# A scan with feed-forward work on one core: coupling matmuls in two parts, outputs sent singly, the tail in another order

**Profile.** One profiled execution on the slowest core, in us unless ns is written; L12 is line 12 of the kernel. 1 busy time (PEld: TensorE's weight loads), 2 busy tenths in 40 slices (PEclk: granted clock), 3 DMA queues, 4 the chain that ended last, 5 costly groups with the idle time before them and its releaser, 6 DMA issues.

```text
span 330.3 us, 8848 instructions
## 1 busy us (share of the span) xinstructions
PE 282.8 (86%) x2711; PEld 157.8 (48%) x2711; DVE 254.7 (77%) x1116; ACT 223.0 (68%) x1031; POOL 142.9 (43%) x364
## 2 busy tenths in 40 slices
PE   2335489949899899999999999999999998999992
PEld 1223244525455455556545655555555554554441
DVE  1787889998799777878887779777977796775541
ACT  5889989895757667776775767776776675752220
POOL 3565645463345455555544535454554453510000
PEclk9999999987999999999999999999999999999999
DMA  5999851722422461333143123611444233323532
GB/s 154 249 245 253 275 174 33 152 41 67 50 47 62 85 78 23 79 66 68 32 81 66 35 57 72 83 35 34 80 77 55 34 77 69 65 43 69 100 64 48
DMA packets 83347, 28.68 MB, mean 87 GB/s; under 512 B 76866, under 2 KB 82788, under 8 KB 83300
## 3 DMA queue, kind: packets, MB, share of 16 engines
q1 hardware_dynamic: 83300, 28.13, 42.4%
HBM read 12.39 MB, written 1.05 MB: 41 GB/s over the span
## 4 chain that ended last, share of the span: by engine, by line
PE 43%; DVE 23%; DMA 10%; ACT 9%; issue 7%; SPq 4%; POOL 2%; DVEq 0%; ACTq 0%; POOLq 0%
PE ps_gate L946 11%; PE ps_up L946 11%; PE ps_out L981 9%; DMA hidT<-hid 9%; DVE ps_up L849 6%; PE ps_out L983 5%; DVE hid L859 3%; SPq L493 2%; DVE y L764 2%; DVE ps_cube L736 2%; DMA stage_g<-in_L_ffn_w_gate_dram 1%; PE ps_scan L938 1%; POOL th_lo L540 1%; ACT wg_hi L664 1%; DVE base L756 1%
## 5 line engine op out<-in xcount | busy, mean ns | idle before, releaser
L981 PE MATMUL ps_out<-wd,hidT 128*128 128x512 f16 x224 | 79.6, 384 | 8.7 <-DMA hidT<-hid 7.9
L540 POOL TENSOR_TENSOR th_lo<-th,th_hi 128x64 f16<-128x64 f32 x128 | 43.5, 340 | 98.3 <-ACT th L625 97.7
L849 DVE SCALAR_TENSOR_TENSOR ps_up<-ps_up,comb,silu 128x96 f32<-128x96 f32 (+2 forms) x288 | 72.6, 305 | 8.8 <-PE ps_up L946 8.6
L983 PE MATMUL ps_out<-wd,hidT 128*128 128x256 f16 x224 | 61.7, 275 | 0.0
L624 ACT ACTIVATE th_hi<-y 128x64 f16<-128x64 f32 x96 | 24.6, 256 | 53.6 <-DVE y L764 52.3
L933 PE MATMUL ps_scan<-th_hi,coup_hi 128*128 128x32 f16 x256 | 44.1, 181 | 16.0 <-ACT th_hi L624 14.4
L938 PE MATMUL ps_scan<-th_lo,coup_hi 128*128 128x32 f16 x256 | 42.9, 181 | 13.2 <-POOL th_lo L540 12.7
L934 PE MATMUL ps_scan<-th_hi,coup_hi 128*128 128x32 f16 x256 | 43.2, 178 | 0.0
L935 PE MATMUL ps_scan<-th_hi,coup_lo 128*128 128x32 f16 x256 | 43.2, 178 | 0.0
L936 PE MATMUL ps_scan<-th_hi,coup_lo 128*128 128x32 f16 x256 | 43.2, 178 | 0.0
L946 PE MATMUL ps_gate<-wg_hi,tok_hi 128*128 128x512 f16 x112 | 43.1, 385 | 0.1
(11 more groups left out here) (106 smaller groups left out, 715.7 us busy)
## 6 DMA issues: line engine op xcount, KB each, us to landing
stage_g<-in_L_ffn_w_gate_dram SPq DMA_DIRECT2D x8, 384.0 KB, 6.2
stage_u<-in_L_ffn_w_up_dram SPq DMA_DIRECT2D x8, 384.0 KB, 6.5
stage_d<-in_L_ffn_w_down_dram SPq DMA_DIRECT2D x4, 768.0 KB, 6.4
out_dram<-x_tok SPq DMA_DIRECT2D x32, 32.0 KB, 1.8
x_tok<-in_x_dram SPq DMA_DIRECT2D x4, 224.0 KB, 6.2
hidT<-hid SPq DMA_TRANSPOSE x56, 3.1
stage_g<-in_L_ffn_ws_gate_dram SPq DMA_DIRECT2D x2, 256.0 KB, 5.5
stage_u<-in_L_ffn_ws_up_dram SPq DMA_DIRECT2D x2, 256.0 KB, 3.1
```

The costliest lines, as they stand in the source:

```text
L540: tt(th_lo[:, :, :], th[:, :, :], th_hi[:, :, :], sub).then_inc(th_lo_ok, 1)
L849: last = stt(out=up_bank(n)[:, a:b], in0=up_bank(n)[:, a:b], scalar=CSCALE if e is None else comb[:, f % 2, e:e + 1], in1=silu_slot(n)[:, ...
L981: mm(ps_out[:, :], hidT[:, g, i, :], wd[:, tile, :, :].rearrange("p a h -> p (a h)"), start=(g == 0 and i == 0), stop=False, skip_group_ch ...
L983: last = mm(ps_out[:, H:2 * H], hidT[:, g, GT + i, :], wd[:, tile, 0, :], start=False, stop=final, skip_group_check=True)
```

**Timings so far.**

| | us |
|---|---|
| median of 3 runs | 330.42 (329.92 to 330.56) |
| the profiled execution, its own time | 332.04 |
| its span in the profile | 330.3 |
| TensorE matmuls busy (share of the span) | 282.8 (86%) |
| VectorE busy | 254.7 (77%) |
| ScalarE busy | 223.0 (68%) |
| GpSimd busy | 142.9 (43%) |
| mean granted TensorE clock | 0.99 of full speed |

**Reference program.**

```python
def _derivative(q, p, drive, coupling, bias):
    i_couple = jnp.tanh(q) @ coupling.T
    dq = q - q ** 3 / 3.0 - p + drive + i_couple + bias
    dp = EPSILON * (q + ALPHA - BETA * p)
    return (dq, dp)
...
(_, _), q_trace = jax.lax.scan(scan_fn, (q0, p0), drive)     # four derivatives in each of 32 steps
...
shared = silu(x @ ws_gate) * (x @ ws_up) @ ws_down            # x: 1024 tokens of 256
logits = x @ router_w                                         # top 4 of 32 experts -> combine
g = einsum('th,ehi->eti', x, w_gate)
u = einsum('th,ehi->eti', x, w_up)
routed = einsum('eti,te,eih->th', silu(g) * u, combine, w_down)
return x_in + shared + routed
```

**Modification.** The matmuls of a stage with the tanh's high half (eight) come first for both halves of the outputs, and those with its low half (four) after them, with the wait for the low half between. A fifth list of items, ONPE2, holds feed-forward matmuls that stand between the two. The bank of `ps_scan` is cleared once in a stage rather than for each half of the outputs. The four outputs of a chunk are put on the queue one after each of the next transposes; those that are left follow at the end. In the stages after the scan the down matmuls get another age (TAIL_DOWN_AGE) in the plan's order. On GpSimd the first of two differences moves into a function of its own. The constants of the plan are new, among them squares and couplings by stage kind and eight stage lengths for four; seven pieces of the weights are split wholly on VectorE where there were five. TH_ON_VECTOR is 0, so the branches under it do nothing.

```diff
--- before
+++ after
@@ -260,9 +260,9 @@
         def plan():
             length = [LENGTHS[min(T // STG, len(LENGTHS) - 1)] + LENGTH_BY_K[T % 4] for T in range(NC * STG)]
             length += [2.0] * (2 * STG)
-            stages = [([], [], [], []) for _ in length]
+            stages = [([], [], [], [], []) for _ in length]
             sync = []
-            EARLY, LATE, ONACT, ONPE = range(4)
+            EARLY, LATE, ONACT, ONPE, ONPE2 = range(5)
             clock = {"vector": 0.0, "scalar": 0.0, "tensor": 0.0}
             done = {}
             FAR = 1.0e9
@@ -309,7 +309,7 @@
                             ready = max(ready, end_of("finish", f - 1, 1))
                         if f == 0:
                             ready = max([ready] + [end_of("lo", p) for p in range(split_for_tile(g * GT + i))])
-                        out.append((n + DOWN_AGE, 0.324, ready, ("down", f, g, i)))
+                        out.append((n + (TAIL_DOWN_AGE if tail[0] else DOWN_AGE), 0.324, ready, ("down", f, g, i)))
                 elif engine == "scalar":
                     p = nxt["hi"]
                     while p in ON_VECTOR:
@@ -413,6 +413,7 @@
                 c, i, k = T // STG, T % STG, T % 4
                 stage = stages[T]
                 scan = T < NC * STG
+                tail[:] = [not scan]
                 if 1 <= c <= NC and i == 0:
                     ready_f[c - 1] = t + 1.6
                 for link, at in enumerate(ROUTE_AT):
@@ -422,13 +423,15 @@
                         if link == LINKS - 1:
                             comb_f[c - 1] = t + 1.0
                 if scan:
-                    fill("vector", stage[EARLY], t + (0.40, 0.14, 0.14, 0.65)[k], t + SQUARE_AT, SPARE[0])
-                    clock["vector"] = max(clock["vector"], t + SQUARE_AT) + 0.42
+                    fill("vector", stage[EARLY], t + (0.40, 0.14, 0.14, 0.65)[k], t + (TH_AT if T < TH_ON_VECTOR else SQUARES[k]), SPARE[0])
+                    clock["vector"] = max(clock["vector"], t + SQUARES[k]) + 0.42
                     free = t + (1.43, 1.14, 0.99, 1.40)[k]
                     fill("scalar", stage[ONACT], free, t + span + 0.26, SPARE[1])
-                    fill("vector", stage[LATE], t + SQUARE_AT + 0.42, t + span, SPARE[2])
-                    fill("tensor", stage[ONPE], t + 1.1, t + span + COUPLE_AT, SPARE[3])
-                    clock["tensor"] = max(clock["tensor"], t + span + COUPLE_AT) + 0.31
+                    fill("vector", stage[LATE], t + SQUARES[k] + 0.42, t + span, SPARE[2])
+                    fill("tensor", stage[ONPE], t + 1.1, t + span + HIGHS[k], SPARE[3])
+                    clock["tensor"] = max(clock["tensor"], t + span + HIGHS[k]) + 0.205
+                    fill("tensor", stage[ONPE2], t + 1.1, t + span + COUPLES[k], SPARE[3])
+                    clock["tensor"] = max(clock["tensor"], t + span + COUPLES[k]) + 0.105
                 else:
                     fill("vector", stage[LATE], t, t + span, 0.1)
                     fill("scalar", stage[ONACT], t, t + span, 0.1)
@@ -440,12 +443,14 @@
             assert nxt["finish"][0] == NC, nxt
             return stages, [item for _, _, item in sorted(sync)]
 
-        LENGTHS, LENGTH_BY_K = [1.834, 2.243, 2.163, 2.086], [0.221, -0.0, -0.069, -0.14]
-        ON_VECTOR = [21, 22, 51, 54, 59]
-        DOWN_LATER, SPLIT_LEAD, DOWN_AGE, LOW_AGE = 3.18, 1.224, -10.555, 0.977
-        PATIENCE = {"vector": -0.015, "scalar": 0.154, "tensor": 0.152}
-        SPARE, COUPLE_AT, SQUARE_AT = [0.168, -0.013, 0.155, 0.216], 0.647, 1.309
+        LENGTHS, LENGTH_BY_K = [1.859, 2.234, 2.168, 2.098, 2.086, 2.074, 2.086, 2.089], [0.173, 0.07, -0.153, -0.061]
+        ON_VECTOR = [9, 13, 16, 17, 29, 44, 48]
+        DOWN_LATER, SPLIT_LEAD, DOWN_AGE, LOW_AGE = 5.736, 3.288, -10.639, -1.897
+        PATIENCE = {"vector": -0.345, "scalar": 0.023, "tensor": 0.078}
+        SPARE, SQUARES, COUPLES, HIGHS = [0.133, -0.051, 0.069, 0.279], [1.436, 1.322, 1.104, 1.268], [0.737, 0.381, 0.487, 0.754], [0.584, 0.506, 0.555, 0.53]
         TRACE = 0
+        TH_AT = 0.231
+        TAIL_DOWN_AGE, TH_ON_VECTOR = 10.0, 0
         STAGES, SYNC = plan()
 
         block = ctx.enter_context(nc.Block())
@@ -487,10 +492,10 @@
 
             outs = out.rearrange("b (c s) h -> c s b h", s=SPC)
 
-            def send(c):
-                sp.wait_ge(res_ok, c + 1)
-                for s in range(SPC):
-                    sp.dma_start(outs[c, s], x_tok[s * B:(s + 1) * B, c, :]).then_inc(out_sent, 16)
+            def send(c, s):
+                if s == 0:
+                    sp.wait_ge(res_ok, c + 1)
+                sp.dma_start(outs[c, s], x_tok[s * B:(s + 1) * B, c, :]).then_inc(out_sent, 16)
 
             def turn(f, g):
                 sp.wait_ge(hlo_ok, LOWS * (NG * f + g + 1))
@@ -499,13 +504,18 @@
                 sp.dma_start_transpose(hidT[:, g, :, :], hid16[:, g, :, :].rearrange("p a c -> p (a c)"))\
                     .then_inc(hidT_in[g], 16)
 
+            rows = []
             for kind, n, g in SYNC:
                 if kind == "load":
                     load(n)
                 elif kind == "turn":
                     turn(n, g)
+                    if rows:
+                        send(*rows.pop(0))
                 else:
-                    send(n)
+                    rows += [(n, s) for s in range(SPC)]
+            for c, s in rows:
+                send(c, s)
             sp.wait_ge(out_sent, 16 * NC * SPC)
 
 
@@ -522,20 +532,21 @@
             add, sub = ALU.add, ALU.subtract
             tt = nc.gpsimd.tensor_tensor
 
+            def p_less(c, s):
+                pool.wait_ge(p_now_ok, c * SPC + s + 1)
+                tt(d_less_p[:, :, :], drive_now[:, :, s, :], p_now[:, :, :], sub).then_inc(dlp_ok, 1)
+
             def p_parts(c, s):
-
-                done = c * SPC + s
-                d = drive_now[:, :, s, :]
-                pool.wait_ge(p_now_ok, done + 1)
-                tt(d_less_p[:, :, :], d, p_now[:, :, :], sub).then_inc(dlp_ok, 1)
-                pool.wait_ge(p_by_ok, 4 * (done + 1))
-                tt(p_part[:, 0:3, :, :], d[:, None, :, :].to_broadcast([P, 3, NH, B]), p_by[:, :, :, :], sub)\
-                    .then_inc(p_part_ok, 1)
+                pool.wait_ge(p_by_ok, 4 * (c * SPC + s + 1))
+                tt(p_part[:, 0:3, :, :], drive_now[:, None, :, s, :].to_broadcast([P, 3, NH, B]), p_by[:, :, :, :],
+                   sub).then_inc(p_part_ok, 1)
 
             def sums(c, s, k):
                 n, done = c * STG + 4 * s + k, c * SPC + s
 
                 def tanh_low():
+                    if n < TH_ON_VECTOR:
+                        return
                     pool.wait_ge(th_ok, n + 1)
                     tt(th_lo[:, :, :], th[:, :, :], th_hi[:, :, :], sub).then_inc(th_lo_ok, 1)
 
@@ -544,6 +555,8 @@
                     pool.wait_ge(dlp_ok, done + 1)
                     tt(x_first[:, :, :], arg(s, 0), d_less_p[:, :, :], add).then_inc(x_first_ok, 1)
                 tanh_low()
+                if done == 0 and k == 0:
+                    p_parts(0, 0)
                 if k == 0:
                     pool.wait_ge(q_by_ok, 4 * (done + 1))
                     pool.wait_ge(p_part_ok, done + 1)
@@ -559,8 +572,10 @@
                 else:
                     if s == SPC - 1:
                         pool.wait_ge(drive_now_ok, c + 1)
+                        p_less(c + 1, 0)
                         p_parts(c + 1, 0)
                     else:
+                        p_less(c, s + 1)
                         p_parts(c, s + 1)
 
             def q_low(c, s):
@@ -732,6 +747,9 @@
 
             def before_coupling(c, s, k):
                 n, done = c * STG + 4 * s + k, c * SPC + s
+                if n < TH_ON_VECTOR:
+                    dve.wait_ge(th_ok, n + 1)
+                    tt(th_lo[:, :, :], th[:, :, :], th_hi[:, :, :], ALU.subtract).then_inc(th_lo_ok, 1)
                 dve.wait_ge(sq_ok, n + 1)
                 stt(out=cubic[:, :, :], in0=sq[:, :, :], scalar=-CUBE[k], in1=arg(s, k), op0=ALU.add, op1=ALU.mult)\
                     .then_inc(cubic_ok, 1)
@@ -928,15 +946,17 @@
                 elif route == "picked":
                     pe.wait_ge(route_step, LINKS * (c - 1) + 2)
                 for m in range(NH):
-                    to = slice(m * P, (m + 1) * P)
-                    acc = ps_scan[:, m * B:(m + 1) * B]
-                    mm(acc, coup_hi[:, 0, to], th_hi[:, 0, :], start=True, stop=False)
-                    mm(acc, coup_hi[:, 1, to], th_hi[:, 1, :], start=False, stop=False)
-                    mm(acc, coup_lo[:, 0, to], th_hi[:, 0, :], start=False, stop=False)
-                    mm(acc, coup_lo[:, 1, to], th_hi[:, 1, :], start=False, stop=False)
-                    pe.wait_ge(th_lo_ok, n + 1)
-                    mm(acc, coup_hi[:, 0, to], th_lo[:, 0, :], start=False, stop=False)
-                    last = mm(acc, coup_hi[:, 1, to], th_lo[:, 1, :], start=False, stop=True)
```

(22 more changed lines are left out.)

**After the run.** Faster: a run takes 2.5% less time than it did.

The changed kernel took 322.62 us (median of 6 runs, 320.91 to 323.62), the kernel before beside it 330.49 us (329.92 to 331.44): a ratio of 0.975, with a 95% interval of 0.9718 to 0.9783, or 7.9 us. In the profiled executions the span fell from 330.3 to 321.3 us.

A forecast was written before the change was run, and what follows sets the result against it. The prediction took TensorE to bound the stretch where most of the change acts, and summed 330.4 - 3 (scan) - 3 (tail) + 1 (new order missing the chip) = 325.4 us, with 320.5 to 330.0 as the range.

The forecast's parts named there:

- TensorE bounds the stretch, so only its idle time can pay: From 116 to 150 us TensorE is busy 33.31 of 34.00 us, so a shorter coupling chain pays only through idle time.
- The shorter way from the tanh's low half to the sum gives 3 us: In the scan, 27 waits for the tanh's low half each give back about 0.1 us, 2.7 us; 3 us counted.
- a feed-forward matmul between the halves: In the scan's coupling, it hides a little more beyond the 2.7 us; in saturated stages the gain is nothing.
- The tail has an idle hole of 5.4 us, and filling it gives 3 us: After the last up projection TensorE idles 5.4 us; two to three down groups there give 2.6 to 3.9 us.
- Outputs sent singly are worth little: Sending outputs singly between transposes gains little, as the end still has four sends of the last chunk.
- One us is lost as the new order of work misses the chip in places: Across the new order of work, 1 us is taken off because engines in order then wait for each other.

**Why the prediction was right in its sum and wrong in its parts.**

The forecast was 325.4 us in a range of 320.5 to 330.0; the kernel took 322.62, faster by 7.9 us where 5.0 were forecast. The main cause of the gain is that TensorE no longer stands idle in front of down matmuls whose transposed hidden tile has not landed. In the kernel before, matmuls waited 7.9 us for such tiles in 7 places (4.5 us in the scan, 3.4 us in the tail), in the changed kernel in none, with nearly the same busy time (282.8 and 282.2 us) and 9.0 us less span. The coupling matmuls of the scan stand behind such a tile: at 108.90 us one ended a wait of 1.40 us, and the coupling whose high half was ready at 107.46 began at 109.77. Two parts of the change were each shown to remove such waits, the order of the tail and the place of the outputs on the DMA queue, and the new constants of the plan seem to do so too. The prediction named only the tail.

- *TensorE bounds the stretch, so only its idle time can pay.* Right: the busy time fell by 0.6 us only, and 8.4 of the 9.0 us of span are idle time.
- *The shorter way from the tanh's low half to the sum gives 3 us.* The size failed. Behind each of 27 waits for the low half four matmuls fewer were to stand, 0.1 us each time. With the new matmul order alone the kernel was 1.0 us faster (ratio 0.9969); with the old order put back in the changed kernel the loss was 0.1%, within the interval. With the new order alone the waits for the low half fell by 4.4 us, but those for the high half rose by 2.7. The likely reading, not tested by itself, is that a stage that is let go earlier comes earlier to its next wait, so that a shorter wait is not a shorter time. The other part of that step, a feed-forward matmul between the halves, hardly exists: only four stand there in the whole kernel.
- *The tail has an idle hole of 5.4 us, and filling it gives 3 us.* The direction and nearly the size were right: the kernel was 2.3 us faster with the tail's order alone (ratio 0.993), and 3.5 us were lost where it alone was undone (0.9855). But the hole was misread. The chain that ended last goes from the last up projection at 319.12 through VectorE, ScalarE and a DMA to a down tile at 324.59, and does not show what else TensorE did meanwhile. Its timeline does: eight down tiles ran there, and it was idle for 0.77 and 1.93 us, 2.7 in all.
- *Outputs sent singly are worth little.* Wrong, and this is the step that missed the largest part. Alone this gave 3.6 us (ratio 0.9892), and the scan ended 3.1 us earlier. The prediction looked at the last outputs, and not at those in the scan, where four of them held the queue for 2.87 us while the data of the next transpose became ready, which started 2.1 us late. The gain comes from their place and not from their number: with the four still together, but behind the next transpose, the kernel was as fast (0.9885).
- *One us is lost as the new order of work misses the chip in places.* Wrong in sign, as far as the runs tell. With the old constants in the changed kernel the ratio was 0.9816 (0.9777 to 0.9854) and not 0.975 (0.9718 to 0.9783), so the new ones gain some 2.2 us there; the two intervals touch, and by the traces it is 1.5 us. In the changed kernel the outputs' place no longer matters (0.976 with four together at their old place in the order, and 0.3 us of waits for the transposed tile). So constants and place look like two remedies for the same waits, whose gains do not add.

The changes made one at a time sum to 2.3 + 1.0 + 3.6 = 6.9 us, and the old constants with all of them gave 6.1 us; the whole change gave 7.9. The time fell into the range partly by luck: a term three times too large stood against one of the wrong sign and one that was left out. What stays open is which constant does it. The age of the low halves, which looked likely, made the old plan 4.7 us slower when it alone was changed. GpSimd's new order was not tried by itself. The single changes without it explain the gain within their intervals, but a share of what is put down to the constants could be its own.

The feed-forward matmuls cost the same before and after: six of them, each with its weight load, take 1.29 us of the chain, 0.215 us each. The Trainium skill, in "TensorE: Matmul & The Clock Gate", section "Back-to-back issue gap", has N/2.4 + 2.5 ns for an isolated one, which gives 216 ns at this width of 512, and the trace agrees. The Trainium skill also states there about 131 ns for a stream of weight loads and matmuls of this width; this stream, at 215 ns, differs, and the measurement decides.

**What to carry to other kernels.**

On a queue in order that carries both results and operands, put a result behind the next operand transfer, and look for it in the queue's own rows: an output that nobody waits for can hold up a transfer that everybody waits for. Before calling a stretch idle because the chain leaves an engine, read that engine's timeline over it. When two parts of a change may cure the same wait, try each both alone and taken out of the whole, or one of them will seem to be worth nothing or everything. A mark that recurs in both kernels, such as one copy in each chunk, tells in which stretch the time was gained.

**What the runs showed of the hardware.**

Four outputs of 32 KB held the queue for 2.87 us at 102.73 us in the kernel before, but 1.71 us at another time (131.57 us), and 3.00 us at 167.76: the time that four such DMAs hold their queue varied by a factor of 1.75. A single one took 0.57 us as a rule in the changed kernel. A transpose held it 1.23 us (median of 56, up to 2.46) and landed 3.1 us after its start (3.0 to 4.9). The Trainium skill, in "DMA: Bandwidth & Descriptors", section "DMA Transpose (X-bar)", says that plain transposes are issued only from the Sync or Scalar queue; no run here moved the outputs to another queue.
